# Seven reorderings outside the attention loop of a MoE, attention, MoE block: token halves, rotation, gates, logits, table loads, last copies

### Which function is being tuned?

```python
def moe(x):                                   # E=8 experts, K=128 tokens each
    affinity = softmax(x @ gate_w)            # B, S, E
    gating, index = top_k(affinity.T, K)      # per batch and expert
    h = silu(x[index] @ Wg) * (x[index] @ Wu) # I=256
    return zeros.at[index].add((h @ Wd) * gating)

def attn(x):                                  # H=16 heads of 8
    aperture, expression = sigmoid(x @ Wa + ba), sigmoid(x @ We + be)
    a = softmax((x @ Wi) @ (x @ Wo).T / sqrt(8)) * aperture[q] * expression[k]
    a = a / (a.sum(-1) + 1e-8)
    o = a @ (x @ Wv)
    # both halves of each head are turned by angle pi*sigmoid(beta_p),
    # scaled by sigmoid(iv_p) * sigmoid(ov_p) * tanh(chi)
    return rotate_and_scale(o) @ Wout

x = x + 0.5 * moe(layernorm(x))
x = x + attn(layernorm(x))
x = x + 0.5 * moe(layernorm(x))
```

### What was edited?

1. `halves`: GpSimd waits once for all 16 normed tiles, where it waited for each batch.
2. ScalarE loads its table of roots with a dummy `Sqrt` before the first variance is there; the exponentials and the tanh of the rotation (`squashed_params`) stand between `root(0, 3)` and `copy_xnT(0, 2)`, where they stood behind the softmax's exponential.
3. `rotation_angles` stands before `route(0)` on VectorE and `rotation_rows` after it; the swap matmul stands behind the gather and writes bank 0.
4. In both layers the logits of batch 2 stand ahead of the turn of batch 3 on TensorE.
5. `gate_one` and `z_weight` are made on GpSimd; VectorE takes the reciprocal of batch 0's gates before attention and of the other three batches inside the first step.
6. At the end of a MoE layer batch 0 is turned before batch 3 is scattered.
7. At the end of attention the last heads are copied after one root instead of three, and the last turned batch is copied on ScalarE instead of VectorE.

```diff
             def halves(l):
+                pool.wait_ge(xn_ready[2 * l], T)
                 for b in range(B):
-                    pool.wait_ge(xn_ready[2 * l], C * (b + 1))
...
             pool.wait_ge(attention_consts, 1)
-            pool.wait_ge(gates_ready, 2)
+            pool.wait_ge(gate_exp_ready, 1)
+            nc.gpsimd.tensor_scalar(gate_one, gate_exp, 1.0, None, ALU.add).then_inc(gate_one_ready, 1)
+            pool.wait_ge(gate_one_ready, 1)
+            nc.gpsimd.tensor_scalar(z_weight[:], gate_one[:, :, 0:H], SUM_EPS, None, ALU.mult).then_inc(z_weight_ready, 1)
+            pool.wait_ge(gates_ready, 1)
...
             extend_values(0)
+            pool.wait_ge(gates_ready, 2)
...
             act.wait_ge(eps_made, 1)
+            nc.scalar.activation(hp[:, 12:13], norm_eps[:], ACT.Sqrt)
             root(0, 0)
-            for b in range(B):
-                if b < B - 1:
-                    root(0, b + 1)
-                copy_xnT(0, b)
+            root(0, 1)
+            copy_xnT(0, 0)
+            root(0, 2)
+            copy_xnT(0, 1)
+            root(0, 3)
+            squashed_params()
+            copy_xnT(0, 2)
+            copy_xnT(0, 3)
...
-            for b in range(B - 1):
-                root(2, b)
+            root(2, 0)
             copy_heads(B * G - 1, 1)
+            root(2, 1)
+            root(2, 2)
             copy_xnT(2, 0)
+            act.wait_ge(combined_turned, B)
+            nc.scalar.copy(combinedT[:, B - 1, :], ps[:, TURN_BANK[B - 1], :]).then_inc(combinedT_ready, 1)
...
                 nc.vector.tensor_tensor(af, ex, ...).then_inc(affinity_ready[l], 1)
-                if l == 0:
-                    rot_steps = Steps(dve, dve_rot)
-                    rotation_angles(rot_steps)
...
                 nc.vector.tensor_copy(threshold_row[:], ...).then_inc(threshold_ready[l], 1)
-                if l == 0:
-                    rotation_rows(rot_steps)
...
+            rot_steps = Steps(dve, dve_rot)
+            rotation_angles(rot_steps)
             route(0)
+            rotation_rows(rot_steps)
             experts(0)
...
-            dve.wait_ge(gate_exp_ready, 1)
-            nc.vector.tensor_scalar(gate_one, gate_exp, 1.0, None, ALU.add).then_inc(gate_one_ready, 1)
             dve.wait_ge(gate_one_ready, 1)
-            nc.vector.reciprocal(expression[:], gate_one[:, :, H:]).then_inc(gates_ready, 1)
-            nc.vector.tensor_scalar(z_weight[:], gate_one[:, :, 0:H], SUM_EPS, None, ALU.mult).then_inc(gates_ready, 1)
-            dve.wait_ge(gates_ready, 2)
+            nc.vector.reciprocal(expression[:, 0:C], gate_one[:, 0:C, H:]).then_inc(gates_ready, 1)
...
                 take(NORM_AT)
+                if isinstance(b, int) and n == 0:
+                    nc.vector.reciprocal(expression[:, C:], gate_one[:, C:, H:]).then_inc(gates_ready, 1)
...
             norm_heads(B - 1, 3, steps)
-            copy_combined(3)
             norm_apply(2, 1, norm_steps)
...
-                if l == 0:
-                    pe.wait_ge(swap_ready, 2)
-                    pe.wait_ge(attn_weights_loaded, 16 * 12)
-                    nc.tensor.matmul(ps[:, 7, 0:D], swap_rows[:], wout_sb[:], ...).then_inc(wout_swapped, 1)
...
                 last.then_inc(facts_gathered[l], 1)
+                if l == 0:
+                    pe.wait_ge(swap_ready, 2)
+                    pe.wait_ge(attn_weights_loaded, 16 * 12)
+                    nc.tensor.matmul(ps[:, 0, 0:D], swap_rows[:], wout_sb[:], ...).then_inc(wout_swapped, 1)
...
-                scatter(0, E - 1, True)
                 pe.wait_ge(weighted_ready[l], E + 1)
-                for b in range(B):
+                def turn_moe(b):
...
+                scatter(0, E - 1, True, (0, 1, 2))
+                turn_moe(0)
+                scatter(0, E - 1, True, (3,))
+                for b in range(1, B):
+                    turn_moe(b)
...
-            for b in range(1, B):
-                turn_xn(0, b)
-                logits(0, b - 1)
-            logits(0, B - 1)
+            turn_xn(0, 1)
+            logits(0, 0)
+            turn_xn(0, 2)
+            logits(0, 1)
+            logits(0, 2)
+            turn_xn(0, 3)
+            logits(0, 3)
...
             logits(1, 1)
+            logits(1, 2)
             turn_xn(2, 3)
-            logits(1, 2)
             logits(1, 3)
```

More of the change, by code:

```diff
@@ L227, in macaron_block @@
         gate_exp_ready, gate_one_ready, gates_ready = sem("gate_exp_ready"), sem("gate_one_ready"), sem("gates_ready")
+        z_weight_ready = sem("z_weight_ready")
         swap_ready, wout_swapped, dve_rot, act_rot, rot_ready = (
@@ L498, in copy_xnT, with squashed_params @@
                 nc.scalar.copy(xnT[:, b, :], ps[:, b, :]).then_inc(xnT_ready[n], 1)
-            def rotation():
+            def squashed_params():
                 act.wait_ge(attn_weights_loaded, 16 * 12)
@@ L503, in rotation, with rotation_sines @@
                 nc.scalar.activation(hp[:, 3:4], head_params[:, 3:4], ACT.Tanh).then_inc(act_rot, 1)
+            def rotation_sines():
                 act.wait_ge(rot_ready, 1)
@@ L517, in route @@
                 if l == 0:
-                    rotation()
+                    rotation_sines()
                 round_weights(l, 0, 0)
@@ L678, in rotation_rows @@
                 dve.wait_ge(wout_swapped, 1)
-                nc.vector.scalar_tensor_tensor(out=w_rot[:], in0=ps[:, 7, 0:D], scalar=hp[:, 14:15], in1=w_rot[:],
+                nc.vector.scalar_tensor_tensor(out=w_rot[:], in0=ps[:, 0, 0:D], scalar=hp[:, 14:15], in1=w_rot[:],
                                                op0=ALU.mult, op1=ALU.add).then_inc(rot_ready, 1)
@@ L905, in _ @@
             attend(0, 0, None, True)
+            dve.wait_ge(z_weight_ready, 1)
             with dve.Fori(0, B - 1) as b:
@@ L970, in route @@
                 last.then_inc(affinity_turned[l], 1)
-                if l == 0:
-                    pe.wait_ge(swap_ready, 2)
-                    pe.wait_ge(attn_weights_loaded, 16 * 12)
-                    nc.tensor.matmul(ps[:, 7, 0:D], swap_rows[:], wout_sb[:], start=True, stop=True).then_inc(wout_swapped, 1)
                 pe.wait_ge(threshold_ready[l], 1)
@@ L987, in route @@
                 last.then_inc(marks_counted[l], 1)
-                if l == 0:
-                    pe.wait_ge(rot_ready, 2)
                 for b in range(B):
@@ L1010, in route @@
                 last.then_inc(facts_gathered[l], 1)
+                if l == 0:
+                    pe.wait_ge(swap_ready, 2)
+                    pe.wait_ge(attn_weights_loaded, 16 * 12)
+                    nc.tensor.matmul(ps[:, 0, 0:D], swap_rows[:], wout_sb[:], start=True, stop=True).then_inc(wout_swapped, 1)
             def experts(l):
@@ L1046, in turn_down, with scatter @@
                     last.then_inc(down_turned[l], 1)
-                def scatter(i, o, final):
+                def scatter(i, o, final, batches=range(B)):
                     u = o % 2
@@ L1051, in scatter @@
                     pe.wait_ge(scatter_ready[l], after(i, o, 2, 2))
-                    for b in range(B):
+                    for b in batches:
                         nc.tensor.matmul(ps[:, b, :], wy_hi[:, u, b, :], place[:, u, b, :], start=False, stop=False, skip_group_check=True)
@@ L1062, in experts @@
                 pe.wait_ge(slot_facts_ready[l], 2)
+                pe.wait_ge(rot_ready, 2)
                 for b in range(B):
```

### Where does the old version spend its time?

How to read it: one execution, slowest core, us unless ns; L and a number is a source line. 1 busy time by engine, 2 the same in 40 slices (tenths; PEclk the granted TensorE clock), 3 DMA queues, 4 the chain that set the end, 5 groups by cost and what they waited for, 6 DMA issues and landing times.

```text
span 480.8 us, 7695 instructions
## 1 busy us (share of the span) xinstructions
PE 397.7 (83%) x2204; PEld 213.2 (44%) x2204; DVE 385.2 (80%) x841; ACT 232.2 (48%) x439; POOL 54.5 (11%) x103
## 2 busy tenths in 40 slices
PE   2702999999778889999999999999977019999995
PEld 1600456776543543333333333334427004567764
DVE  6698957788789888999898899987546889577883
ACT  2400453432341157777777777778863003543322
POOL 4520002122000010000000000000014400011210
PEclk9999999999897669999999999999996558999998
DMA  6100002223069721111112111100200000022103
GB/s 178 46 0 0 1 1 67 65 58 92 4 237 287 274 79 46 45 46 46 44 49 56 60 49 52 44 1 2 67 1 0 0 1 1 1 65 65 41 25 89
DMA packets 25767, 27.48 MB, mean 57 GB/s; under 512 B 3920, under 2 KB 17488, under 8 KB 25680
## 3 DMA queue, kind: packets, MB, share of 16 engines
q1 hardware_dynamic: 25744, 27.20, 18.6%
HBM read 17.08 MB, written 9.98 MB: 56 GB/s over the span
## 4 chain that ended last, share of the span: by engine, by line
PE 64%; DVE 16%; issue 12%; ACT 4%; POOL 1%; DMA 1%; DVEq 0%; ACTq 0%; POOLq 0%
PE ps L1151 14%; PE ps L1161 13%; PE ps L1136 6%; PE ps L1038 5%; DVE probs L748 4%; DVE neg_max L810 3%; PE ps L1021 3%; PE ps L1053 3%; PE ps L1023 3%; PE ps L1054 3%; PE ps L1022 3%; ACT probs L599 2%; PE ps L963 2%; PE ps L1170 2%; DVE heads_out L709 2%
## 5 line engine op out<-in xcount | busy, mean ns | idle before, releaser
L810 DVE TENSOR_REDUCE neg_max<-ps 128x1 f32<-128x512 f32 x256 | 161.1, 681 | 14.3 <-PE ps L1136 14.2
L599 ACT ACTIVATE probs<-ps 128x512 f32<-128x512 f32 x256 | 136.8, 601 | 44.0 <-PE ps L1151 42.8
L1136 PE MATMUL ps<-stacks 63*128 63x512 f32 x256 | 105.7, 494 | 3.3 <-DVE neg_max L810 2.6
L1151 PE MATMUL ps<-stacks 64*128 64x512 f32 x256 | 95.0, 462 | 4.9 <-ACT probs L599 4.8
L1151 PEld LDWEIGHTS ps<-stacks 64*128 64x128 f32 x256 | 41.3, 190 | 76.3 <-ACT probs L599 65.7
L1161 PE MATMUL ps<-probs,v_ext 128*32 128x512 f32 x512 | 69.0, 612 | 0.0
L1136 PEld LDWEIGHTS ps<-stacks 63*128 63x128 f32 x256 | 43.8, 196 | 19.5 <-DVE neg_max L810 15.0
L525 ACT CAST stacks<-ps 128x512 fp32r<-128x512 f32 x32 | 17.2, 588 | 67.5 <-PE ps L1002 67.5
L771 DVE TENSOR_TENSOR vae_and_gates<-heads_out,ps 128x512 f32<-128x512 f32 x32 | 21.9, 686 | 21.3 <-ACT heads_out L533 19.3
L453 POOL TENSOR_TENSOR w_lo<-w_gu,w_hi 128x512 fp32r<-128x512 f32 x16 | 20.6, 1295 | 150.1 <-ACT w_hi L512 150.1
L748 DVE TENSOR_TENSOR probs<-slot_row,slot 128x1024 f16<-128x1024 f16 x32 | 36.5, 1219 | 0.1
(11 more groups left out here) (150 smaller groups left out, 539.2 us busy)
## 6 DMA issues: line engine op xcount, KB each, us to landing
stacks<-parts_dram SPq DMA_DIRECT2D x64, 128.0 KB, 2.4
parts_dram<-part_hi SPq DMA_DIRECT2D x8, 512.0 KB, 3.5
parts_dram<-part_lo SPq DMA_DIRECT2D x8, 512.0 KB, 5.8
w_gu<-in_L_ffn_Wg_dram SPq DMA_DIRECT2D x16, 128.0 KB, 2.1
w_gu<-in_L_ffn_Wu_dram SPq DMA_DIRECT2D x16, 128.0 KB, 2.2
wd_sb<-in_L_ffn_Wd_dram SPq DMA_DIRECT2D x16, 128.0 KB, 2.2
x<-in_L_attn_x_dram SPq DMA_DIRECT2D x4, 256.0 KB, 3.7
stacks<-k_rows_dram SPq DMA_DIRECT2D x2, 512.0 KB, 6.6
```

Source lines behind the costliest of these rows:

```text
L599: nc.scalar.activation(probs[:, u // HG, u % HG, :], ps[:, RING + ring_bank(step, u), :], ACT.Exp, scale=SCORE_SCALE).then_inc(probs_ready, 1)
L810: nc.vector.tensor_reduce(neg_max[:, g, col, qt:qt + 1], ps[:, ring_bank(step, u), :], AX.X, ALU.max, negate=True).then_inc(max_taken, 1)
L1136: nc.tensor.matmul(ps[:, ring_bank(step, u), :], q_stack[rows, g, pp, chunk(qt)], k_stack[rows, g, pp, :], start=True, stop=True).then_inc ...
L1151: nc.tensor.matmul(ps[:, RING + ring_bank(step, u), :], k_stack[rows, g, pp, chunk(c)], q_stack[rows, g, pp, :], start=True, stop=True).th ...
```

### How fast was the old version?

| what | value |
|---|---|
| median of three runs | 482.2 us |
| the profiled execution's own time | 482.52 us |
| its span | 480.8 us |
| PE (TensorE) busy | 397.7 us (83%) |
| DVE (VectorE) busy | 385.2 us (80%) |
| ACT (ScalarE) busy | 232.2 us (48%) |
| POOL (GpSimd) busy | 54.5 us (11%) |
| chain that ended last: PE, DVE, issue, ACT | 64%, 16%, 12%, 4% |

### What was predicted before the run?

Outside the attention loop, chains hopping between engines were taken to bound the kernel. Terms: 1.5 + 0.7 + 0.8 + 0.9 - 0.2 - 0.8 - 0.2 = 2.7 us less, 479.5 us; range 477.6 to 481.3.

### Faster or slower?

The edit hardly moved the run time (-0.37%).

| | median us | runs |
|---|---|---|
| before | 482.31 | 20, 481.25 to 483.85 |
| changed | 480.9 | 20, 478.45 to 482.4 |

The ratio is 0.9963, with a 95% interval of 0.9952 to 0.9974: 1.4 us less in the medians. The profiled execution of the changed kernel took 482.09 us, one of its longer ones, and its span is only 0.5 us under the 480.8 of before. So the traces show where time moved, and the medians show how much. In the changed kernel's 20 runs the time goes with the mean granted clock of TensorE: the six shortest, 478.45 to 480.07 us, have 0.936 to 0.943, and the eight longest, 481.38 to 482.4, have 0.922 to 0.925.

A forecast was written before the change was run, and what follows sets the result against it.

The forecast's parts named there:

- the bared copy: First norm and end of attention: the new logits order leaves the last batch's copy uncovered, some 0.7 us lost at each.
- Gates: Start of attention: a quarter of the reciprocal stays, the rest moves into the first step; 1.5 us of 1.9 gained.
- Rotation angles and rows out of the first routing: First routing: the affinities' copy no longer waits behind the angles, 0.7 us gained, nor the marks behind the rows, 0.8.
- Swap matmul behind the gather: Ahead of the first expert: the swap matmul costs 0.2 us.
- First norm: First norm stage: TensorE ends it; the bared copy, some 0.7 us, and parameter loads, about 1, make it end 0.8 later.
- End of attention: End of attention: heads copy 0.4 us earlier, ScalarE copy saves 0.1, bared last copy takes 0.7 back; 0.2 lost.
- Turn of batch 0 ahead of the last scatter: End of both MoE layers: batch 0's turn starts one scatter earlier, 0.4 to 0.5 us gained each, 0.9 together.
- GpSimd's halves after the whole norm: First norm: without the halves beside it the last batch's norm falls from 2.38 us to about 1.1, but TensorE ends the stage.
- The rival: Parameters land 3 us later than counted and attention's first step returns the moved reciprocal: near 483.5 us; slower had chance 0.04.

### Why was the prediction right on the side and on the range, and where it missed?

The kernel became faster by 1.4 us, 482.31 to 480.9, inside the forecast range of 477.6 to 481.3; the forecast was 479.5, a gain of 2.7 us. The main cause of the gain is work taken out of chains. Moving the gates off VectorE's path at the start of attention gave 1.3 us alone, and the two pieces of the rotation gave 1.5 us in the trace of the first routing; they were not run alone. The main cause of the gain being so small is the new order of the logits (those of batch 2 ahead of the turn of batch 3): with the old order put back, the changed kernel went from 480.9 to 478.0 us, and the new order added alone to the kernel before cost 1.8 us. The forecast had charged it 1.4 us, 0.7 in each layer. It costs more in the changed kernel because the old order also hides part of a wait for parameter loads: with it the first softmax came 1.94 us sooner, where the bared copy alone cost 1.04.

- Gates, forecast 1.5 us of 1.9: right. Alone they gave 1.3 us (0.9972, 0.9958 to 0.9985), and the maxima resumed 1.85 us sooner after the exponential of the gates. The reciprocal of 1.34 us that moved into the first attention step gives part of that back: two groups of products there start 3.59 us apart instead of 2.74. A faster granted clock in the same trace (0.70 against 0.53 from 170 to 178 us) hides much of it, so the 1.3 us are partly clock.
- Rotation angles and rows out of the first routing, forecast 0.7 and 0.8: right to a tenth in the trace. The changed kernel is 1.54 us behind at the first softmax, 0.84 behind at the threshold rounds and 0.04 behind at the marks.
- Swap matmul behind the gather, forecast 0.2 lost: nothing was lost; the first expert starts at 66.48 us (66.51 before), and the swap fits into the wait for the last copied tokens.
- First norm, forecast 0.8 us later: this is the step that failed, by its size; the stage ends 1.54 us later, at the first softmax. That the last parameter load lands near 15.3 us was right (15.28). That this costs TensorE "about 1 us" was too little: it stood idle for 1.81 us, and with the loads issued early the softmax came 1.96 us sooner (19.58 us). The bared copy, taken as 0.7 us, cost 1.04 alone: the wait for turn and copy is 0.68, and matmul and weight load of the last logits no longer run in one piece with those before (1.88 us for a batch at the end, 3.42 for two in a row). With the old order and the early loads together the softmax started at 18.40 us, 1.6 sooner than in the kernel before; that is what the stage could have gained. So the 1.54 us are made of 1.60 gained, 1.18 lost to the order (19.58 against 18.40) and 1.96 lost to the parameter loads. The forecast had 0.7 and about 1 for the two losses, which leaves about 0.9 for the gain: all three were too small, and the two losses together by more.
- End of attention, forecast 0.2 lost (0.5 gained by the two copies, 0.7 lost by the bared one): too little as well, by the bared copy. From the table load to the last addition it took 6.87 us before and 6.43 to 6.45 with the new copies, in the three traces that kept the clock at 1.00 there: 0.4 gained. From the last addition to the second softmax it took 9.51 us before and 10.49 to 10.51 in all four traces with the new order: 1.0 lost. That is 0.6 lost. In the changed kernel's own trace the two stretches together grew by 1.8 us, from 16.38 to 18.16. The other 1.2 is clock: the granted clock fell to 0.5 about 357 us there and near 365 us in the kernel before, and the projection of the last batch took 2.08 us, not 1.16. The prediction had no term for that. It is no fixed cost of the change: with the halves made by batch again the same end of attention took 16.93 us.
- Turn of batch 0 ahead of the last scatter, forecast 0.9 for both layers: about 0.6 in the traces, and not isolated by a run. The first addition of the first layer comes 0.45 us sooner, counted from the first expert. At the end of the kernel only the first of four additions gains that; the second has to wait 0.21 us for the turn of batch 1, which still stands behind the last scatter, and the last one ends at 476.90 us instead of 477.04, 0.2 sooner counted from the first expert.
- GpSimd's halves after the whole norm: the prediction gave this part no gain by itself, since TensorE ends the stage, and that was right. With this part alone undone the time was 480.7 us, the same within the noise. The stretch of the last norm from 1.11 to 2.38 us is real but off the path. With the old order and the early loads in place, the late halves fall beside the softmax and cost it 0.5 us. The Trainium skill, GPSIMD Engine Reference, Key points, says that GpSimd shares its SBUF interfaces with VectorE and that they contend when VectorE runs in a two-port mode or reads two SBUF inputs. The product of two SBUF tensors in the softmax falls under that sentence, and the traces agree: 0.78 us beside GpSimd, 0.29 without it. The norm reads one tensor and was stretched too, to 2.38 us; whether it ran in a two-port mode no run here shows.

The rival, that parameters landing 3 us late and a moved reciprocal that comes back whole turn the change into a loss (483.5 us), did not come: the loads landed as counted, and the reciprocal came back in part. The time lies 0.4 us inside the slow end of the range: that the missed sizes did not carry it out owes something to luck. Single traces carry over 1 us of clock either way, so the terms above do not add up exactly to the 1.4 us of the medians; the table load, the rotation, the earlier turn and the end of attention were read from traces and not run alone.

### What carries over to other kernels?

An instruction that waits for something from outside, a load above all, should not stand in an in-order engine's list ahead of a copy that the critical engine wants; here moving four small loads forward was worth 1.7 to 1.9 us. Turn the last batch before the logits of the one before it, so that its copy hides behind them: what looks like waiting less in the middle bares the copy at the end. And a norm that a neighbour engine stretches is worth nothing to unstretch while another engine ends the stage; delayed work may collide later with something that is on the path, as the softmax's product did here (0.78 us instead of 0.29).

### What was not expected of the hardware?

- The same kernel's time moves with the granted clock: 478.45 us at a mean of 0.943, 482.4 at 0.922. A stage that gains a microsecond can lose it to the clock in the next one, so a gain of under 1 us is better read between two milestones of one stage than in the time. A milestone far behind the change is no better than the time: with the order of the logits alone changed, the 1.04 us lost at the first softmax were gone at the end of attention.
- The table load of ScalarE took 1.28 us each time and the next activation followed at once: the dummy's load ran from 0.80 to 2.08 us and its activation started at 2.09. The Trainium skill, ScalarE: Activation LUTs, What ACT_TABLE_LOAD costs, has 1283 ns for the load, with which the trace agrees, and a drain of 1380 ns on top. That drain is not seen here, neither from idle nor behind the last exponential: that one ends at 352.91, the load starts at 352.93, and the root follows at 354.23. Moving the load ahead of the first data let the first norm start at 6.30 us instead of 7.06, 0.1 of it by an earlier landing of x.
